# Causal attention by head pairs in two row halves, with a ring of three banks for the maxima and no cleared buffers

**Trace summary.** One profiled execution on the slowest core, in us unless ns is written; L12 is line 12 of the kernel. 1 busy time (PEld: TensorE's weight loads), 2 busy tenths in 40 slices (PEclk: granted clock), 3 DMA queues, 4 the chain that ended last, 5 costly groups with the idle time before them and its releaser, 6 DMA issues. The chain is left out here.

```text
span 1020.4 us, 17907 instructions; the slowest of 8 cores (998.4 to 1020.4 us)
## 1 busy us (share of the span) xinstructions
PE 823.3 (81%) x6211; PEld 443.8 (43%) x6211; DVE 662.4 (65%) x1619; ACT 533.4 (52%) x1506; POOL 230.0 (23%) x237
## 2 busy tenths in 40 slices
PE   2575629853939999999689898989889989998987
PEld 1265203232202223222345554565555566566566
DVE  4996898963957787850476467737656764663673
ACT  2311125641005555568377558846656864774773
POOL 0100770002000000000056206502541640550430
PEclk9788558966558999999798999989799887887997
DMA  4100013005530000000061024204203310410210
GB/s 113 31 1 1 0 31 118 0 21 114 60 39 1 1 1 1 1 1 2 19 177 41 21 75 123 49 1 140 74 21 101 91 31 18 151 44 1 60 38 6
DMA packets 31710, 46.34 MB, mean 45 GB/s; under 512 B 6603, under 2 KB 27124, under 8 KB 30724
## 3 DMA queue, kind: packets, MB, share of 16 engines
q1 hardware_dynamic: 29588, 44.13, 17.9%
q10 hardware_dynamic: 1968, 1.05, 0.5%
q0 software_dynamic: 64, 0.01, 0.0%
HBM read 24.38 MB, written 2.10 MB: 26 GB/s over the span
## 5 line engine op out<-in xcount | busy, mean ns | idle before, releaser
L858 DVE TENSOR_REDUCE part_max<-psum 128x1 f32<-128x512 f32 (+3 forms) x256 | 147.3, 632 | 49.3 <-PE psum L755 42.2
L851 ACT ACTIVATE weights<-psum 128x936 f32<-128x936 f32 (+3 forms) x128 | 110.8, 884 | 130.7 <-PE psum L777 116.9
L1225 ACT ACTIVATE probs<-psum,neg_max,q_scale 128x86 f32<-128x86 f32 (+5 forms) x320 | 130.0, 424 | 45.2 <-DVE neg_max L1307 45.2
L755 PE MATMUL psum<-k_all,q_all 96*128 96x512 bf16 (+3 forms) x256 | 103.8, 428 | 38.6 <-DMA q_all<-query_parts 15.6
L1278 DVE TENSOR_TENSOR products<-psum,tabs 128x464 f32<-128x464 f32 (+5 forms) x192 | 89.5, 526 | 52.1 <-ACT sq_k L1195 30.2
L1363 POOL TENSOR_TENSOR probs<-probs,inv_sums 128x344 f32<-128x344 f32 (+5 forms) x96 | 63.3, 660 | 115.3 <-DVE inv_sums L1316 82.1
L1066 PE MATMUL psum<-ys,w_qk 128*128 128x464 f32 (+5 forms) x192 | 80.4, 547 | 8.7 <-PEq L1394 6.4
L777 PE MATMUL psum<-q_all,k_all 99*128 99x468 bf16 (+3 forms) x256 | 82.9, 355 | 1.2 <-ACT weights L851 0.9
L755 PEld LDWEIGHTS psum<-k_all,q_all 96*128 96x128 bf16 x256 | 25.6, 101 | 133.3 <-DVE part_max L858 98.6
L1078 PE MATMUL psum<-w_v,ys 128*86 128x512 f32 (+5 forms) x160 | 81.9, 638 | 0.0
L1367 POOL MEMSET products<- 128x64 f32 x6 | 0.9, 152 | 358.3 <-POOLq L1866 250.7
(11 more groups left out here) (240 smaller groups left out, 1539.8 us busy)
## 6 DMA issues: line engine op xcount, KB each, us to landing
w_qk<-in_w_qk SPq DMA_DIRECT2D x6, 1024.0 KB
swapped<-products SPq DMA_DIRECT2D x32, 116.0 KB, 2.7
swapped<-products SPq DMA_DIRECT2D x32, 108.0 KB, 2.3
swapped<-products SPq DMA_DIRECT2D x32, 98.0 KB, 2.2
w_v<-in_w_v SPq DMA_DIRECT2D x6, 512.0 KB
wo<-in_w_out SPq DMA_DIRECT2D x6, 512.0 KB
swapped<-products SPq DMA_DIRECT2D x32, 90.5 KB, 2.2
swapped<-products SPq DMA_DIRECT2D x32, 81.5 KB, 2.1
```

The lines of the kernel that those rows point to most:

```text
L755: mm = pe.matmul(bank[:, 0:keys], r.q_all[0:MAX_ROW, h, qt * P:(qt + 1) * P], r.k_all[0:MAX_ROW, h, kb * BT:kb * BT + keys], start=True, s ...
L851: act.activation(r.weights[:, i % 4, :, q0:BT], r.pairs[i % 2][:, :, q0:BT], ACT.Exp).then_inc(sem.exp_done, 1)
L858: dve.tensor_reduce(r.part_max[:, a, qt, kb:kb + 1], max_bank(m, i)[1][:, 0:max_keys(qt, kb)], AX.X, ALU.max).then_inc(sem.part_max_done, 1)
L1225: e = act.activation(r.probs[:, n % 3, part, g * kc:(g + 1) * kc], s_ps[part][:, g * kc:(g + 1) * kc], ACT.Exp, bias=r.neg_max[:, n % 2, i ...
```

**Timings so far.**

| | before |
|---|---|
| median of 3 runs | 1016.19 us (1015.62 to 1022.1) |
| the profiled execution | 1022.16 us |
| its slowest core, first to last instruction | 1020.4 us |
| the spans of its 8 cores | 998.4 to 1020.4 us |
| mean granted clock of the slowest core | 0.849 |
| busy: PE, VectorE, ScalarE, GpSimd | 81%, 65%, 52%, 23% |
| VectorE maxima of the attention (L858) | 256 instructions, 147.3 us busy |
| ScalarE exponentials of the attention (L851) | 128 instructions, 110.8 us busy |
| TensorE scores for maxima (L755), for weights (L777), values (L795) | 103.8, 82.9, 60.0 us busy |

**Reference program.**

```python
def _L1_attn_ref(x, W_qkv, b_qkv, W_o, b_o):
    H = 16
    D = C // H                      # C = 128, D = 8
    scaling = D ** (-0.5)
    qkv = x @ W_qkv + b_qkv
    q, k, v = jnp.split(qkv, 3, axis=-1)     # then to (b, H, t, D)
    ...
    scores = jnp.einsum('bhqd,bhkd->bhqk', q, k) * scaling
    mask = jnp.tril(jnp.ones((t, t), dtype=bool))
    scores = jnp.where(mask[None, None, :, :], scores, -jnp.inf)
    probs = jax.nn.softmax(scores, axis=-1)
    out = jnp.einsum('bhqk,bhkd->bhqd', probs, v)
    return out.transpose(0, 2, 1, 3).reshape(b, t, c) @ W_o + b_o

x = x + _L0_attn_ref(_layernorm(x), ...)     # an oscillator recurrence
x = x + _L0_ffn_ref(_layernorm(x), ...)      # 8 experts, the best one is taken
x = x + _L1_attn_ref(_layernorm(x), ...)
x = x + _L1_ffn_ref(_layernorm(x), ...)      # 6 levels of windowed attention and a feed-forward
```

**Patch.** The heads are taken in eight pairs. The stacked rows of the first head of a pair stand on partitions 0 to 51 and those of the second on 64 to 115, so the buffers have 128 partitions and half the columns for each. A step is one tile of keys for one pair; the two score matmuls of a step use different row halves of TensorE, and so do two following matmuls for maxima. The values of two key tiles and two heads go into the four strips, and the turning of the outputs, a matmul with a matrix of ones and zeros, adds the strips of one head. The maxima are made 44 ahead of the steps (32 of the first pair and 12), then two in every step. Banks 5 to 7 form one ring, through which maxima, turned maxima and turned outputs pass. The maxima are negated and cut into bf16 parts before they are turned. The copy of the sums moves from VectorE to ScalarE. Keys and queries go straight from one on-chip buffer into the other, without DRAM: 24 transfers for the first two pairs and 24 for the other six. GpSimd no longer clears the two buffers; the rows of ones come with the row for the padding by DMA. Weights are laid out on the host in the new order of heads.

The diff, cut to its core; in the attention block from TensorE on, the removed lines are those of the listing above and are left out here.

```diff
+PAD_ROW, MAX_ROW, ROWS = KPROD, KPROD + 1, KPROD + 4
+
+FIRST_PAIRS = 2
+PAIR_RANGES = ((0, FIRST_PAIRS), (FIRST_PAIRS, HEADS // 2))
...
-            pool.dma_start(r.k_row_f[:, :], r.d['k_row']).then_inc(sem.rows_loaded, 16)
+            pool.dma_start(r.k_row_f[:, :], r.d['k_rows']).then_inc(sem.rows_loaded, 16)
             pool.dma_start(r.q_row_f[:, :], r.d['q_row']).then_inc(sem.rows_loaded, 16)
-            pool.memset(r.q_all[0:MAX_ROW, :, :], 0.0).then_inc(sem.rows_cleared, 1)
-            pool.memset(r.k_all[:, :, :], 1.0).then_inc(sem.rows_cleared, 1)
             pool.wait_ge(sem.rows_loaded, 32)
             pool.tensor_copy(r.k_row[:, :], r.k_row_f[:, :]).then_inc(sem.rows_cast, 1)
             pool.tensor_copy(r.q_row[:, :], r.q_row_f[:, :]).then_inc(sem.rows_cast, 1)
 
         @block.sync
         def _(sp):
-            sp.wait_ge(sem.rows_cleared, 2)
             sp.wait_ge(sem.rows_cast, 2)
-            sp.dma_start(r.k_all[PAD_ROW:PAD_ROW + 1, :, :], r.k_row[:, :].unsqueeze(1).to_broadcast([1, HEADS, T])
-                         ).then_inc(sem.rows_placed, 16)
-            sp.dma_start(r.q_all[PAD_ROW:PAD_ROW + 1, :, :], r.q_row[:, :].unsqueeze(1).to_broadcast([1, HEADS, WIN])
-                         ).then_inc(sem.rows_placed, 16)
+            for half in range(2):
+                at = 64 * half + PAD_ROW
+                sp.dma_start(r.k_all[at:at + 4, :, :], r.k_row[:, :].unsqueeze(1).to_broadcast([4, UNITS, T])
+                             ).then_inc(sem.rows_placed, 16)
+                sp.dma_start(r.q_all[at:at + 1, :, :], r.q_row[:, :].unsqueeze(1).to_broadcast([1, UNITS, WIN])
+                             ).then_inc(sem.rows_placed, 16)
...
-def by_dimension(parts, heads):
-
-    return parts[heads.start * D_C:heads.stop * D_C].rearrange("(h e) t -> e h t", e=D_C)
-
-
-def stack_keys(engine, r, sem, i, heads):
-
-    engine.dma_start(r.k_all[i * D_C:(i + 1) * D_C, heads, :], by_dimension(r.d_k[PRODUCTS[i][1]], heads)
-                     ).then_inc(sem.stack_loaded[min(heads.start, 1)], 16)
-
-
-def stack_queries(engine, r, sem, i, heads):
-    engine.dma_start(r.q_all[i * D_C:(i + 1) * D_C, heads, :], by_dimension(r.d_q[PRODUCTS[i][0]], heads)
-                     ).then_inc(sem.stack_loaded[2 + min(heads.start, 1)], 16)
+def fill(engine, to, parts, i, part, half, which, semaphore):
+
+    p0, p1 = PAIR_RANGES[which]
+    at, rows = 64 * half + i * D_C, slice(64 * half + p0 * D_C, 64 * half + p1 * D_C)
+    engine.dma_start(to[at:at + D_C, p0:p1, :], parts[rows, part, :]).then_inc(semaphore, 16)
+
+
+def fill_keys(engine, r, sem, i, half, which):
+
+    fill(engine, r.k_all, r.k_parts, i, PRODUCTS[i][1], half, which, sem.keys_stacked[which])
+
+
+def fill_queries(engine, r, sem, i, half, which):
+    fill(engine, r.q_all, r.q_parts, i, PRODUCTS[i][0], half, which, sem.queries_stacked[which])
+
+
+FILLS = 16 * 2 * len(PRODUCTS)
 
 
 def causal_projections(nc, r, sem):
@@ -606,18 +609,28 @@
         def _(sp):
             for part in range(3):
                 sp.wait_ge(sem.k_part_ready[part], BLOCKS)
-                sp.dma_start(r.d_k[part], r.k_parts[:, part, :]).then_inc(sem.k_stored[part], 16)
-            for i, (_, part) in enumerate(PRODUCTS):
-                sp.wait_ge(sem.k_stored[part], 16)
-                stack_keys(sp, r, sem, i, slice(0, NH))
+                for i, (_, of) in enumerate(PRODUCTS):
+                    if of == part:
+                        for half in range(2):
+                            fill_keys(sp, r, sem, i, half, 0)
+            for i in range(len(PRODUCTS)):
+                for half in range(2):
+                    fill_keys(sp, r, sem, i, half, 1)
+
+        @block.gpsimd
+        def _(pool):
+            pool.wait_ge(sem.q_part_ready, 3)
+            for i in range(len(PRODUCTS)):
+                for half in range(2):
+                    fill_queries(pool, r, sem, i, half, 1)
...
+            act.wait_ge(sem.q_part_ready, 3)
+            for i in range(len(PRODUCTS)):
+                for half in range(2):
+                    fill_queries(act, r, sem, i, half, 0)
...
-    maxb = (banks[5], banks[6])
-    misc, acc = banks[7], banks[4]
-
-    MAXES = [(a, qt, kb) for qt in range(WTILES) for a in range(NH) for kb in range(BLOCKS)]
-    STEPS = [(kt, pair) for kt in range(TILES) for pair in range(2)]
-    NM, NSTEP = len(MAXES), len(STEPS)
+    ring, acc = banks[5:8], banks[4]
+    PAIRS = HEADS // 2
+
+    MAXES = [(half, qt, kb) for qt in range(WTILES) for kb in range(BLOCKS) for half in range(2)]
+    NM, NSTEP = len(MAXES), TILES
     NTILE = NSTEP // 2
+    LAST = PAIRS * NSTEP
     WFIRST = TILES - WTILES
-
-
-
-    LEAD, FULL = 12, 24
-
-    def maxima_by(n, i):
-
-        ahead = LEAD + (NM - LEAD) * i // FULL if i <= FULL else NM + max(0, min(LEAD, 2 * (i - FULL - 2)))
-        return min((GROUPS - 1) * NM, n * NM + ahead)
-
-    def maximum_at(k):
-
-        return 1 + k // NM, k % NM
-
-    def max_bank(m, i):
-
-        turns = [*maxb, *banks[0:4]] if m == 0 else maxb
-        return len(turns), turns[i % len(turns)]
+    LAST_TURN = LAST - NSTEP - 3
+
+
+
+    LEAD, TURN = 12, 4
+    def maxima_by(g):
+
+        return min(PAIRS * NM, NM + LEAD + 2 * (g + 1))
+
+    def slot_bank(slot):
+
+        turns = [*ring, *banks[0:4]] if slot < NM else ring
+        return turns[slot % len(turns)]
+
+    def taken_for(slot):
+
+        return slot - 6 if slot < NM else max(NM, slot - 2)
...
-        @block.sync
-        def _(sp):
-
-            for i in range(len(PRODUCTS)):
-                stack_keys(sp, r, sem, i, slice(NH, HEADS))
-                stack_queries(sp, r, sem, i, slice(NH, HEADS))
-            for m in range(GROUPS):
-
-                sp.wait_ge(sem.max_split, 4 * m + 4)
-                for i in range(3):
-                    sp.dma_start(r.q_all[MAX_ROW + i:MAX_ROW + i + 1, m * NH:(m + 1) * NH, :].rearrange("p a (q t) -> p (a q) t", t=P),
-                                 r.max_parts[:, i, :]).then_inc(sem.max_placed, 16)
-            sp.wait_ge(sem.max_placed, 48 * GROUPS)
-
         @block.gpsimd
         def _(pool):
-            pool.wait_ge(sem.base_loaded, 16)
-            scale_tables(pool, r, sem, 0)
+
+            for m in range(PAIRS):
+                pool.wait_ge(sem.slot_taken, turned_slot[m] + 1)
+                for half in range(2):
+                    at = 64 * half + MAX_ROW
+                    pool.dma_start(r.q_all[at:at + 3, m, :].rearrange("i (q t) -> i q t", t=P), r.max_rows[12 * half:12 * half + 12, m % 2, :]
+                                   ).then_inc(sem.max_placed, 16)
+                if m == 0:
+                    pool.wait_ge(sem.base_loaded, 16)
+                    scale_tables(pool, r, sem, 0)
+            pool.wait_ge(sem.max_placed, 32 * PAIRS)
 
         @block.tensor
         def _(pe):
+            slot = 0
+            def maxima(k):
+                m, (half, qt, kb) = k // NM, MAXES[k % NM]
                 keys = max_keys(qt, kb)
+                bank = slot_bank(slot)
+                rows = slice(64 * half, 64 * half + MAX_ROW)
+                wait(pe, sem.slot_taken, taken_for(slot + 1 - half))
                 diag = kb == BLOCKS - 1
+                mm = pe.matmul(bank[:, 0:keys], r.q_all[rows, m, qt * P:(qt + 1) * P], r.k_all[rows, m, kb * BT:kb * BT + keys],
                                start=True, stop=not diag, skip_group_check=True)
                 if diag:
                     mm = pe.matmul(bank[:, keys - P:keys], r.ident_bf[:, :], r.causal_bf[:, 0, :], start=False, stop=True, skip_group_check=True)
+                mm.then_inc(sem.slot_filled, 1)
 
             def turn_maxima(m):
+                pe.wait_ge(sem.max_split, 4 * m + 4)
+                pe.wait_ge(sem.slot_taken, taken_for(slot))
+                pe.matmul(turned_max(slot_bank(slot)), r.max_parts[:, :], r.ident_bf[:, :], start=True, stop=True, skip_group_check=True
+                          ).then_inc(sem.slot_filled, 1)
+            def weights(g):
+                n, kt = g // NSTEP, g % NSTEP
                 q0 = first_query(kt)
+                wait(pe, sem.exp_done, g - 1)
+                if kt == 0:
+                    pe.wait_ge(sem.max_placed, 32 * (n + 1))
                 diag = kt >= WFIRST
+                for half in range(2):
+                    rows = slice(64 * half, 64 * half + ROWS)
+                    mm = pe.matmul(banks[2 * (g % 2) + half][:, q0:BT], r.k_all[rows, n, kt * P:(kt + 1) * P], r.q_all[rows, n, q0:BT],
+                                   start=True, stop=not diag, skip_group_check=True)
                 if diag:
                     q1 = (kt - WFIRST + 1) * P
+                    for half in range(2):
+                        mm = pe.matmul(banks[2 * (g % 2) + half][:, q0:q1], r.ident_bf[:, :], r.causal_bf[:, 1, P - (q1 - q0):P], start=False,
+                                       stop=True, skip_group_check=True)
```

(150 more changed lines are left out.)

217 lines of the change are left out of this document (56 added, 161 removed).

**Predicted.** It took the experts as waiting for GpSimd's clearing and steps at 1.35 us, above VectorE's 1.15 us; 32 us from the experts plus 36 us from the attention, 68 us, left 948, rounded to 945 us, 8 in 10 between 915 and 972.

**After the run.** Run time went down by 2.9%.

| | before | after |
|---|---|---|
| median | 1017.26 us, 4 runs | 985.87 us, 4 runs (981.93 to 995.05) |
| ratio after / before | | 0.9714, 95% interval 0.9631 to 0.9797 |
| the profiled execution | 1022.16 us | 981.93 us |
| spans of its 8 cores | 998.4 to 1020.4 us | 961.0 to 980.1 us |
| busy on the slowest core: PE, VectorE, ScalarE, GpSimd | 81, 65, 52, 23% | 79, 64, 54, 22% |

The change makes the kernel 2.9% faster, 31 us, where 71 us were forecast. In the profiled execution after, the two dies differ a little (medians 978.0 and 966.3 us), so stages are compared over all eight cores.

What follows compares the result with a forecast made beforehand.

Steps and rivals of the forecast that it cites:

- 68 us before rounding: Whole kernel: 32 us less in the experts and 36 us less in the attention, leaving 948 us, rounded to 945 us.
- The experts, 32 us less: Experts: VectorE's 128x8 select of 32.34 us waits for GpSimd's clearing; without it about 0.3 us, so 32 us go.
- First stacks 5 us earlier without DRAM: Attention, before the first maxima: first stacks ready perhaps 5 us earlier without the trip through DRAM.
- The lead, 57 us to 26 us: Attention before its first step: 44 maxima (24 us) instead of 76, and no 15.6 us wait for the second query stack.
- The steps, 179 us at 1.35 us a step with maxima: Attention's 128 steps: 106 with two maxima at 1.35 us, 143 us; 13 us of waits; last 22 steps 23 us.
- the forecast waits between pairs: Attention steps: 13 us of waits between pairs of heads, added to the 143 us of steps with maxima.
- strongest case against: Attention steps: halves in turn, clock at 0.50, 2.65 us a step, 339 us, total near 1110 us; slower by over 1%: 0.03.

**Why the predicted gain was too large.**

The prediction was 945 us, 71 us less. 31 us came. Of its 68 us before rounding 36 were to come from the attention, which took 263.6 us before and 266.6 after. Its parts, one by one:

- **The experts, 32 us less: right.** It read a 32.34 us select of VectorE as a wait for GpSimd's clearing of the key buffer, and took all of it as gained. (It also read that nothing else was in progress; TensorE had matmuls until 121 us of the 144, which didn't change the gain.) The stage got 34.7 us shorter on the mean of the cores, and with the clearing put back alone the kernel took 1017.01 us, ratio 0.998 to the kernel before. The Trainium skill, page SBUF — State Buffer, section "SBUF: two separate sides", has VectorE and GpSimd share a pair of ports under "an exclusive lock, not a bandwidth split": whichever of a VectorE instruction in a two-port mode and a GpSimd instruction starts first has the pair, and the other waits. The trace agrees, with 32.34 us for a select that otherwise takes 0.29 us, begun 2 us after the first clearing; in which mode the select runs isn't seen in it.
- **First stacks 5 us earlier without DRAM: wrong.** From the first projection to the first maximum it took 33.2 us after and 29.9 before. On core 0 the transfers kept the DMA engines at a share of 0.53 to 0.58, where it had been 0.53 to 0.65 before, and there are now 24 of them for the first two pairs, the queries' issued by ScalarE over 9.9 us.
- **The lead, 57 us to 26 us: nearly right.** 44 maxima ahead instead of 76 and no wait for a second stack gave 31.7 us. Of the 6 us over the forecast, 5.09 us are on core 0 a wait for the first maxima's rows, whose transfer took 8.3 us while fills were running, and 1.6 us on the median.
- **The steps, 179 us at 1.35 us a step with maxima: the step that failed.** They took 201.7 us on the mean of the cores, and 210.2 on the slowest, against 176.3 us before. Where the clock stood at 1.00 the forecast was near: a step with maxima (from one exponential's start to the next) took 1.54 us there on the mean of all cores, where 1.35 us and the forecast waits between pairs make 1.47 us; in the kernel before it was 1.50 us. Where the clock stood at 0.50 the step took 2.2 us. The prediction took the clock of 1.00 for all steps without giving a reason and had its loss only in its strongest case against, at 0.50 throughout and with halves one after the other (2.65 us a step, 1110 us in all; the 0.90 us in it stands in none of its rows, and the sum gives 1105). The halves do overlap: a pair of 468 or 512 columns holds TensorE for 0.21 us at the clock of 1.00. The clock was lost in part.

**The main cause of the measured outcome:** the kernel is faster by the clearing that is gone, 31 us, and by nothing else: with the clearing put back alone it took 1017.01 us, the time of the kernel before. What the attention gained ahead of its first step (25.7 us) it lost in its steps (25.4 us), where the granted clock was 0.98 to 0.99 before and 0.80 to 0.93 after. Between the slowest and the fastest core after, the same instructions took 210.2 us at 0.80 and 192.2 us at 0.93, 18 us for 0.13 of clock. An estimate from that slope (139 us for 1.0 of clock) puts the steps near 185 us at 0.98, so about 17 of the 25 us are the clock. The other 8 are put down to the loop of VectorE, TensorE and three banks, where VectorE has 134 us of work in the steps instead of 114, since fewer maxima are made ahead; they were not tried by themselves. That the clock is a cause and not an effect is shown by the pair of scores issued twice in each step: with about 0.2 us more of TensorE's work the clock was 0.94 to 0.98, and the steps took 195.8 us instead of 201.7.

**Why the clock is lost** is shown in part. Two things moved it, and both are in the change. The first is how much work TensorE has in a step. With the clock at 1.00, TensorE on core 0 was busy for 95% of the time before and for 80% after, as the pairs run side by side. With the scores issued twice that was 88%, and with one matmul of 128 rows added in each step 95%; in both the clock fell to 0.50 no more, but for 3 us on one core, though the first adds matmuls of 52 rows only. The second is how many rows the matmuls have. In the kernel before, matmuls of 49 rows instead of 96 for the maxima, in the same order and number, brought the mean clock of the steps from 0.98 to 0.58 to 0.83 and cost 102 us (77 us in the fastest execution): the clock rose only 73 to 165 us after the first step. The change brings matmuls of 49 and 52 rows in the place of 96 and 99, two at a time. Which of the two makes the clock fall after it has risen in the changed kernel, or whether they are one thing, no run separates.

A matmul of 128 rows and 4 columns between the two halves of every pair was meant to keep them from overlapping. The clock then stood at 0.50 in all steps on all cores, and the kernel took 1114.59 us. But most pairs only changed partners, 126 against 205 starting together on core 0, so that run doesn't say what the overlap is worth; that its time is near the 1110 us of the case against is luck. The Trainium skill, page TensorE: Matmul & The Clock Gate, section "What's actually happening", has the clock set by how busy the engine has been. The busy share of the profile alone isn't it here, since TensorE was busy for 20.00 of 20 us at 0.50 in that run, and the measurement decides; as the ends of matmuls are modelled, that share may count time in which no columns went through. The same page names the level of 1.2 GHz for an engine that was idle; here it was held for 325 us under matmuls without a pause in the profile.

What stays open: why the clock of the changed kernel falls on one core at 308 us for 55 us and on another only at 353 us for 14 us, with the same instructions. With one matmul of 128 rows added in each step to the kernel with the separating matmuls, two of eight cores had the higher clock for 82 and 109 us and four hardly ever (1202.33 us). The wait for the first maxima's rows and the slow first fill were read from the trace and not tried.

**What to carry to other kernels.**

A matmul that contracts fewer rows is not only as slow as one with many (512 columns at the clock of 1.00: 0.39 us with 49 rows and with 96), it can cost the granted clock, and then the matmuls around it take up to twice as long; rows of zeros that look wasteful may be what brings the clock up. Work taken off TensorE can cost it too. Before packing heads into row halves, look at the granted clock of the stage in windows, and count the step at both levels. And where a tiny VectorE instruction lasts tens of microseconds, as the select of 32.34 us, look at what GpSimd does at the same time.

**What the runs showed of the hardware.**

- TensorE busy for 20.00 of 20 us had the granted clock at 0.50 in some windows and at 1.00 in others, with the same program; with a matmul of 4 columns between the halves of every pair it was 0.50 for 325 us on eight cores.
- A matmul of 128 rows and 4 columns between two row halves parts them, but each half then starts together with the next matmul of the other rows: 126 such pairs on one core, against 205 without it.
- Taking 47 rows of zeros out of the maxima's matmuls made the kernel 102 us slower (1012.9 to 1114.67 us; 77 us in its fastest execution), with the clock at 0.50 for 73 to 165 us after the first step instead of 3 to 8.
- Adding 26 us of TensorE work (scores issued twice in 128 steps) left the time where it was, 985.06 against 985.87 us, and the clock stood at 0.50 after the first 9 us of the steps on one core only, for 3 us.
- A 128x8 select of 0.29 us lasted 32.34 us while GpSimd cleared two buffers (6.94 and 27.42 us). With four clearings of half the size, two selects lasted 15.76 and 14.39 us.
